# Projecting keys and later values two context chunks at a time, with 64-row tiles for the low part of the last weight rows

## The edit

- In each pair the keys are projected in steps 1, 3, 5 and 7 for two chunks (8 and 0, 1 and 2, 3 and 4, 5 and 6) and in step 8 for chunk 7. The four 128-row products of both chunks come first; then the product with `wkrl` is made with the 64 rows of the high part alone, once for each chunk. The high part of the last context rows lies in rows 64 to 127 of `cr` in even chunks and in rows 0 to 63 in odd ones and in chunk 8. The product of low by low is dropped for these chunks.
- The values of the second half of the heads are made in the same way, two groups at a time, in steps 4, 6 and 8 of pair 1 and step 0 of pair 2; chunk 8 follows unpaired in step 2.
- The looks of a chunk come one step later than before; those of chunks 6 and 7 are both in step 8.
- The units whose maxima TensorE subtracts (DIRECT), so that VectorE leaves them out, are units 4, 8, 12, 16 and 17 of pairs 0 and 2 in place of 2, 6, 10 and 14. Unit 17 has one tile of 64 keys.
- The first projections (pair 0's keys and the first half's values) stay one chunk at a time; their last context rows arrive by one transfer for each chunk.

In the diff below the same substitution of names on ScalarE, in the table that hands out banks, and in the first conversion of the context is left out.

```diff
-DIRECT = {p * NU + 2 * g for p in (0, 2) for g in (1, 3, 5, 7)}
+DIRECT = {p * NU + j for p in (0, 2) for j in (4, 8, 12, 16, 17)}
 VG = [(_jt, min(_jt + 2, JT)) for _jt in range(0, JT, 2)]
 
 
     return range(2 * j, min(2 * j + 2, JT)), rows_of(2 * j)
 
 
+VORDER = [0, 2, 1, 3, 4, 6, 5, 7, 8, 10, 9, 11, 12, 14, 13, 15, 16, 17]
+VALUES_AT = {(1, 4): ((0, 2), (1, 3)), (1, 6): ((4, 6), (5, 7)), (1, 8): ((8, 10), (9, 11)), (2, 0): ((12, 14), (13, 15)),
+             (2, 2): ((16,), (17,))}
+KEYS_AT = {1: (8, 0), 3: (1, 2), 5: (3, 4), 7: (5, 6), 8: (7,)}
+LOOKS_AT = [((), ()), *((((c, 0),), ((c, 1),)) for c in (8, *range(6))), (((6, 0), (6, 1)), ((7, 0), (7, 1)))]
+
+
 def new_values(p, g):
 
-    c = p * NCH + g - NCH - 2
-    return (2 * c, 2 * c + 1) if 0 <= c < NCH else ()
-
-
-def next_chunk(g):
-
-    return (g - 1) % NCH
+    return VALUES_AT.get((p, g), ())
+
+
+def vplace(half, g):
+
+    return VORDER.index(g) if half else g
+
+
+def new_keys(g):
+
+    return KEYS_AT.get(g, ())
+
+
+def new_looks(g, part):
+
+    return LOOKS_AT[g][part]
+
+
+def rest_rows(c):
+
+    hi, lo = slice(0, REST), slice(REST, P)
+    return (hi, lo) if c & 1 or c == NCH - 1 else (lo, hi)
 
...
             def context_in(i):
                 a, b = RAW[i]
-                for part in range(2):
-                    rows = P if part == 0 else REST
-                    sp.dma_start(raw[0:rows, a:b, part, :],
-                                 ctxT[part * P:part * P + rows, a * CHUNK:b * CHUNK].rearrange(
-                                     "p (c k) -> p c k", k=CHUNK)).then_inc(raw_in[i], 16)
+                sp.dma_start(raw[:, a:b, 0, :],
+                             ctxT[0:P, a * CHUNK:b * CHUNK].rearrange("p (c k) -> p c k", k=CHUNK)).then_inc(raw_in[i], 16)
+                for c in range(a, b):
+                    sp.dma_start(raw[rest_rows(c)[0], c, 1, :],
+                                 ctxT[P:D_CTX, c * CHUNK:(c + 1) * CHUNK]).then_inc(raw_in[i], 16)
 
...
-                pool.tensor_tensor(cr[REST:P, cols], raw[0:REST, c, 1, :], cr[0:REST, cols].bitcast(F32),
+                hi, lo = rest_rows(c)
+                pool.tensor_tensor(cr[lo, cols], raw[hi, c, 1, :], cr[hi, cols].bitcast(F32),
                                    ALU.subtract).then_inc(crlo, 1)
 
...
-            def values(half, g):
-
-                a, b = VG[g]
-                ps = bank_free("values", half, g)
+            def values(half, *gs):
+
                 cols = slice(half * 4 * XD, (half + 1) * 4 * XD)
-                for jt in range(a, b):
-                    r = rows_of(jt)
-                    keys = slice(jt * P, jt * P + r)
-                    o = ps[0:r, (jt - a) * 256:(jt - a) * 256 + 256]
-                    terms = ((c1h, wv1h), (c1h, wv1l), (c1l, wv1h), (cr, wvrh), (cr, wvrl))
-                    for t, (s, w) in enumerate(terms):
-                        ins = mm(o, s[:, keys], w[:, cols], start=(t == 0), stop=(t == len(terms) - 1))
-                ins.then_inc(vp_done, 1)
-
-            def keys(p, c):
-
-                w = keys_of(c)
-                chunk = slice(c * CHUNK, c * CHUNK + w)
+                to = [bank_free("values", half, g) for g in gs]
+
+                def part(i, jt):
+                    r, at = rows_of(jt), (jt - VG[gs[i]][0]) * 256
+                    return to[i][0:r, at:at + 256], slice(jt * P, jt * P + r)
+
+                for i, g in enumerate(gs):
+                    terms = ((c1h, wv1h), (c1h, wv1l), (c1l, wv1h), (cr, wvrh), (cr, wvrl))[:6 - len(gs)]
+                    for n, jt in enumerate(range(*VG[g])):
+                        o, keys = part(i, jt)
+                        for t, (s, w) in enumerate(terms):
+                            ins = mm(o, s[:, keys], w[:, cols], start=(t == 0 and (n == 0 or len(gs) == 1)), stop=(t == 4))
+                    if len(gs) == 1:
+                        ins.then_inc(vp_done, 1)
+                if len(gs) > 1:
+                    for n in range(2):
+                        for i, g in enumerate(gs):
+                            jt = VG[g][0] + n
+                            o, keys = part(i, jt)
+                            hi = rest_rows(jt // 4)[0]
+                            ins = mm(o, cr[hi, keys], wvrl[hi, cols], start=False, stop=(n == 1))
+                            if n == 1:
+                                ins.then_inc(vp_done, 1)
+
+            def keys(p, *cs):
+
                 cols = slice(p * P, (p + 1) * P)
-                ps = bank_free("keys", p, c)
-                terms = ((wk1h, c1h), (wk1h, c1l), (wk1l, c1h), (wkrh, cr), (wkrl, cr))
-                for t, (s, m) in enumerate(terms):
-                    ins = mm(ps[:, 0:w], s[:, cols], m[:, chunk], start=(t == 0), stop=(t == len(terms) - 1))
-                ins.then_inc(kp_done, 1)
+                for c in cs:
+                    w, chunk = keys_of(c), slice(c * CHUNK, c * CHUNK + keys_of(c))
+                    ps = bank_free("keys", p, c)
+                    terms = ((wk1h, c1h), (wk1h, c1l), (wk1l, c1h), (wkrh, cr), (wkrl, cr))[:6 - len(cs)]
+                    for t, (s, m) in enumerate(terms):
+                        ins = mm(ps[:, 0:w], s[:, cols], m[:, chunk], start=(t == 0), stop=(t == 4))
+                    if len(cs) == 1:
+                        ins.then_inc(kp_done, 1)
+                if len(cs) > 1:
+                    for c in cs:
+                        w, chunk, hi = keys_of(c), slice(c * CHUNK, c * CHUNK + keys_of(c)), rest_rows(c)[0]
+                        mm(bank_at["keys", p, c][:, 0:w], wkrl[hi, cols], cr[hi, chunk], start=False, stop=True).then_inc(kp_done, 1)
 
...
                     if ahead:
-                        keys_lo(p + 1, next_chunk(g))
-                    if ahead and p and g == 0:
-                        look_max(p + 1, next_chunk(g), 0)
-                        look_max(p + 1, next_chunk(g), 1)
+                        for c in new_keys(g):
+                            keys_lo(p + 1, c)
                     if u not in DIRECT:
                         sub_unit(u)
-                    if ahead and not (p and g == 0):
-                        look_max(p + 1, next_chunk(g), 0)
-                        look_max(p + 1, next_chunk(g), 1)
+                    if ahead:
+                        for c, qt in new_looks(g, 0):
+                            look_max(p + 1, c, 2 * qt)
+                            look_max(p + 1, c, 2 * qt + 1)
                     if p and 3 <= g < 7:
                         invert(p - 1, g - 3)
                     if ahead:
-                        look_max(p + 1, next_chunk(g), 2)
-                        look_max(p + 1, next_chunk(g), 3)
-                    sub_unit(u + 1)
+                        for c, qt in new_looks(g, 1):
+                            look_max(p + 1, c, 2 * qt)
+                            look_max(p + 1, c, 2 * qt + 1)
+                    if u + 1 not in DIRECT:
+                        sub_unit(u + 1)
...
-                    if ahead:
-                        keys(p + 1, next_chunk(g))
-                    for i in new_values(p, g):
-                        values(1, i)
+                    if ahead and new_keys(g):
+                        keys(p + 1, *new_keys(g))
+                    for gs in new_values(p, g):
+                        values(1, *gs)
                     scores(u)
                     if ahead:
-                        looks(p + 1, next_chunk(g), 0)
+                        for c, qt in new_looks(g, 0):
+                            looks(p + 1, c, qt)
                     if p and g == 0:
                         spread_max(p)
                     if ahead and p and g == 2:
                     if u and (ahead or g == 0):
                         attend_chunk(*before(p, g))
                     if ahead:
-                        looks(p + 1, next_chunk(g), 1)
+                        for c, qt in new_looks(g, 1):
+                            looks(p + 1, c, qt)
                     scores(u + 1)
                     if g == 2 and not ahead:
                         spread_den(p - 1)
```

More of the change, by code:

```diff
@@ L375, in perceiver @@
                 if ahead:
-                    takes(("keys", p + 1, next_chunk(g)), klo, place(p + 1, next_chunk(g)) + 1)
-                for i in new_values(p, g):
-                    takes(("values", 1, i), vp_out, len(VG) + i + 1)
+                    for c in new_keys(g):
+                        takes(("keys", p + 1, c), klo, place(p + 1, c) + 1)
+                for gs in new_values(p, g):
+                    for i in gs:
+                        takes(("values", 1, i), vp_out, len(VG) + vplace(1, i) + 1)
                 takes_scores(p * NU + 2 * g)
                 if ahead:
-                    takes_looks(p + 1, next_chunk(g), 0)
+                    for c, qt in new_looks(g, 0):
+                        takes_looks(p + 1, c, qt)
                 if p and g == 0:
@@ L386, in perceiver @@
                 if ahead:
```

(25 more changed lines are left out.)

## The computation

```python
ctx = jnp.concatenate([context, prompt_ctx, img_ctx], axis=1)   # 4416 x 192
k = ctx @ w_k                                                   # 192 x 512: 8 heads of 64
v = ctx @ w_v
sim = jnp.einsum('bhid,bhjd->bhij', qh, kh) * SCALE
attn = jax.nn.softmax(sim, axis=-1)
out = jnp.einsum('bhij,bhjd->bhid', attn, vh)
```

## Where the time went without the edit

| | |
|---|---|
| time, median of 3 runs | 431.34 us (431.21 to 431.49) |
| profiled execution: its time, its span | 432.55 us, 430.6 us |
| granted TensorE clock, mean | 1.00 |
| PE busy | 416.5 us (97%) |
| PEld busy (weight loads) | 338.3 us (79%) |
| DVE busy | 323.4 us (75%) |
| ACT busy | 239.4 us (56%) |
| POOL busy | 175.7 us (41%) |
| share of PE in the chain that ended last | 88% |

### One profiled run, no edit

One profiled execution on the slowest core, in us unless ns is written; L12 is line 12 of the kernel. 1 busy time (PEld: TensorE's weight loads), 2 busy tenths in 40 slices (PEclk: granted clock), 3 DMA queues, 4 the chain that ended last, 5 costly groups with the idle time before them and its releaser, 6 DMA issues.

```text
span 430.6 us, 9065 instructions
## 1 busy us (share of the span) xinstructions
PE 416.5 (97%) x3595; PEld 338.3 (79%) x3595; DVE 323.4 (75%) x598; ACT 239.4 (56%) x452; POOL 175.7 (41%) x103
## 2 busy tenths in 40 slices
PE   9899999999999999999999899999899999999997
PEld 7688766666677887877666666477689999999997
DVE  4678628888967869658999667458459899998883
ACT  4766365444555454454444656434657867777651
POOL 1456004888665665726888678803200000000000
PEclk9999999999999999999999999999999999999999
DMA  7992000000000000000000000599001645650000
GB/s 237 236 268 77 0 2 2 2 1 2 2 2 2 0 2 2 0 21 32 2 2 0 2 2 2 182 306 381 7 2 49 216 152 209 209 207 2 2 2 25
DMA packets 18345, 30.63 MB, mean 71 GB/s; under 512 B 2368, under 2 KB 13888, under 8 KB 18304
## 3 DMA queue, kind: packets, MB, share of 16 engines
q1 hardware_dynamic: 18176, 29.79, 21.7%
q0 software_dynamic: 128, 0.26, 0.3%
HBM read 29.79 MB, written 0.26 MB: 70 GB/s over the span
## 4 chain that ended last, share of the span: by engine, by line
PE 88%; DVE 4%; DMA 4%; ACT 2%; issue 1%; POOL 1%; SPq 0%; DVEq 0%; POOLq 0%
PE bank L1339 14%; PE bank L1324 12%; PE bank L1233 10%; PE bank L1222 9%; PE bank L1553 6%; PE bank L1558 6%; PE bank L1554 6%; PE bank L1243 5%; DMA raw<-ctxT 4%; PE bank L1576 3%; PE bank L1575 3%; PE bank L1578 3%; PE bank L1417 2%; DVE ering L932 1%; PE bank L1365 1%
## 5 line engine op out<-in xcount | busy, mean ns | idle before, releaser
L888 DVE TENSOR_REDUCE mx<-bank 128x1 f32<-128x512 f32 (+1 forms) x144 | 87.5, 658 | 22.4 <-PE bank L1243 22.1
L932 DVE TENSOR_TENSOR ering<-bank,mb 128x512 f32<-128x512 f32 (+1 forms) x128 | 79.2, 663 | 23.9 <-PE bank L1324 19.2
L695 ACT ACTIVATE ering<-ering 128x512 f32<-128x512 f32 (+1 forms) x128 | 74.2, 614 | 26.3 <-DVE ering L932 26.2
L561 POOL TENSOR_TENSOR esum<-esum,ering 128x1024 f32<-128x1024 f32 (+1 forms) x32 | 74.4, 2326 | 15.3 <-ACT ering L695 12.4
L561 POOL TENSOR_TENSOR esum_odd<-esum_odd,ering 128x1024 f32<-128x1024 f32 (+1 forms) x26 | 60.9, 2344 | 28.0 <-ACT ering L695 26.6
L1339 PE MATMUL bank<-ering,v 128*64 128x256 f32 (+1 forms) x560 | 68.7, 386 | 2.0 <-ACT pvs L709 2.0
L1324 PE MATMUL bank<-qh,ks 64*128 64x256 f32 (+1 forms) x560 | 64.2, 289 | 0.9 <-DVE ering L932 0.8
L648 ACT ACTIVATE ks<-bank 128x512 fp32r<-128x512 f32 (+1 forms) x36 | 20.9, 579 | 72.0 <-PE bank L1233 72.0
L1339 PEld LDWEIGHTS bank<-ering,v 128*64 128x64 f32 (+1 forms) x560 | 37.2, 136 | 25.2 <-issue 5.2
L1324 PEld LDWEIGHTS bank<-qh,ks 64*128 64x128 f32 (+1 forms) x560 | 48.0, 184 | 10.4 <-issue 7.9
L1553 PE MATMUL bank<-xh,gu_l 128*128 128x256 f32 x180 | 47.2, 284 | 0.0
(11 more groups left out here) (212 smaller groups left out, 886.0 us busy)
## 6 DMA issues: line engine op xcount, KB each, us to landing
wgu<-exp_wgu SPq DMA_DIRECT2D x8, 1408.0 KB, 6.2
wd<-exp_wd SPq DMA_DIRECT2D x8, 640.0 KB, 7.4
wdt_s<-wdT SPq DMA_DIRECT2D x3, 1024.0 KB, 9.7
raw<-ctxT SPq DMA_DIRECT2D x3, 512.0 KB, 7.4
wgu<-base_wgu SPq DMA_DIRECT2D x1, 1408.0 KB, 5.9
raw<-ctxT SPq DMA_DIRECT2D x5, 256.0 KB, 8.0
wd<-exp_wd SPq DMA_DIRECT2D x16, 64.0 KB, 7.2
wd<-base_wd SPq DMA_DIRECT2D x1, 640.0 KB, 9.2
```

The costliest lines, as they stand in the source:

```text
L561: pool.tensor_tensor(acc_e, acc_e, ering[n % RING][0:r, :, part, :], ALU.add).then_inc(summed, 1)
L695: act.activation(e, e, ACT.Exp, scale=XD ** -0.5).then_inc(e_ready, 1)
L888: dve.tensor_reduce(mx[:, k, c:c + 1], bank_at["look", p, c, k][:, 0:keys_of(c)], AX_X, ALU.max).then_inc(pr_max, 1)
L932: dve.tensor_tensor(ering[u % RING][0:r, h, 0:n, :], bank_at["scores", u, h][0:r, 0:n * T].rearrange("p (n t) -> p n t", n=n), top_of, ALU ...
```

## Timing with the edit

| | before | changed |
|---|---|---|
| time, median (all runs) | 431.28 us (431.21 to 431.49) | 439.69 us (439.15 to 441.61) |
| profiled execution: its time, its span | 432.55, 430.6 us | 439.52, 437.5 us |
| PE busy | 416.5 us (97%) | 415.0 us (95%) |
| PEld busy | 338.3 us | 333.0 us |
| DVE, ACT, POOL busy | 323.4, 239.4, 175.7 us | 322.3, 240.4, 175.6 us |

A forecast was written before the change was run, and what follows sets the result against it. TensorE was taken as the bound. Savings of 2.5 (keys), 1.9 (values) and 1.2 us (stops), less 0.4 us for direct units, gave 5.2 us; 1.7 us of waits left 3.5 us: 427.8 us, range 425.6 to 431.2 us.

The forecast's parts named there:

- TensorE bounds the stretch: Between 184.00 and 229.90 us TensorE is busy 45.74 of 45.90 us, so work taken from it should shorten the time.
- The new waits, 1.7 us: Waits on VectorE's eight looks in step 8 and ScalarE's two conversions before the exponentials: about 1.7 us given back.
- this way to the other side: Looks and doubled keys hold banks and exponentials: 9 us of TensorE waits, about 435 us; chance of slower 0.09.
- The ends of a pair: Step 8: eight looks give VectorE 5.3 us of work in a row just before the maxima are wanted.
- One slot saved for two 64-row products: Keys and values: two 64-row products replacing two full ones run as one, saving 0.23 us or 0.12 us each time.
- for the keys, 2.5 us of the forecast: Twelve doubled key steps in three pairs: nine save 0.23 us and three about 0.15 us, 2.5 us in all.
- For the values, 1.9 us of the forecast: Eight doubled value groups save two slots of 0.12 us each, 1.9 us in all.
- Fewer stops to project keys, 1.2 us: TensorE stops twelve times fewer to project keys, each with a restart estimated at 0.1 us: 1.2 us.
- the work term: TensorE's work over the whole change: 5.2 us less, from keys, values and fewer stops, minus 0.4 us for direct units.

## Review

### Why the prediction was wrong

The prediction said 427.8 us, a gain of 3.5 us: 5.2 us less work for TensorE, of which 1.7 us are given back in waits. The time was 439.69 us, 8.4 us longer than before. The main cause is that the keys of two chunks are projected in one step (a doubled step) and none in the next, which bunches the work of VectorE and ScalarE behind them. With the keys alone put back to one chunk in a step, over all 128 rows, and everything else as changed, the kernel took 433.7 us, 6.0 us less; about 4.0 of these belong to the doubling itself and 2.0 to the 64-row products in it. With the values put back too it took 431.1 us, the time before (ratio 0.999, 0.9977 to 1.0003).

- **TensorE bounds the stretch.** Right before the change, where it was busy for 45.74 of 45.90 us, and wrong after it. The reading took VectorE's share, 38.70 of 45.90 us, for slack. It was slack only as long as VectorE's work came evenly, once in a step. In the changed kernel a doubled key block, the conversion, two low parts, a subtraction, four maxima, a subtraction, exponentials, weighted values, looks and scores form a closed ring of 12.17 us in pair 0, where two steps took 11.30 us before, all of it TensorE's work.
- **The new waits, 1.7 us.** This is the step that failed. In two steps of pair 0 alone TensorE waited some 1.5 us: 1.0 us in the weighted values of the step without keys, and in the doubled one 0.2 us in the weighted values and 0.2 us around the looks (the rough products for the maxima of the next pair of heads). The prediction had named this way to the other side, exponentials and banks held too long, with 9 us of waits, and gave it too small a chance. Two tests bear on the row of VectorE's work. Three units of scores whose maxima TensorE subtracts in VectorE's place, moved from the steps without keys to the doubled steps with the same work in all, brought the time to 436.1 us, 3.6 us less. Taking one subtraction ahead of two maxima brought it to 442.0 us: the exponentials came in time, and TensorE waited 1.20 us for a bank instead.
- **The ends of a pair.** The prediction feared the eight maxima of step 8. On their own they cost no measurable time: the kernel with the late looks and single keys and values was as fast as before.
- **One slot saved for two 64-row products.** Two of them do run as one, and for the keys, 2.5 us of the forecast, the slot was saved: a doubled block with its scores took 2.65 us, and 2.88 us with full products. For the values, 1.9 us of the forecast, the sum left out the change between 128-row and 64-row products, about 0.2 us each time. A block of four value groups with its scores became 0.1 us shorter where 0.48 us were counted (4.98 us for the four groups against two times 2.48 us before), so about 0.4 us of the 1.9 are left for four blocks.
- **Fewer stops to project keys, 1.2 us.** Each of the twelve was put at 0.1 us. Where scores stand on both sides of the keys, as in pair 0, a stop costs two changes of tiling, 0.4 us. This and the saved slot took TensorE's work in two steps of pair 0 from 11.30 to about 10.7 us (an estimate from the starts), so the work term was not too large there; the waits took more than all of it.
- **The tiles in this order.** With full 128-row products in the same order the time was 437.7 us, 2.0 us less than with tiles, and a second pair of kernels with another order of VectorE gave 2.0 us again. The prediction gave this no term. The two tiles of a pair end together, so ScalarE got the first chunk 0.23 us later after the start of the block (2.59 against 2.36 us), and the looks of that chunk then waited for it. All later links of the ring are equally long in both kernels, and the distance between two doubled blocks is 12.16 against 11.95 us. That the 2.0 us come through this handover is read from the traces and not isolated by a run.
- **The values.** The prediction gave their grouping no cost. Four groups in one step and none in the next cost 2.6 us (433.7 against 431.1 us). In one step of pair 1 that is left without values TensorE waits for a bank that VectorE still reads and for an exponential (0.65 and 0.26 us), and in pair 2 it waits 1.1 us for ScalarE's copy of the weighted values of the pair before.

### What to carry to other kernels

An engine that is busy 84% of a stretch is no slack for a neighbour's work in bursts: when two steps are merged, write down the ring from the merged block through the other engines and back, add the starts, and compare it with the bounding engine's work for the same two steps. A pair of side-by-side tiles saves only what is left after the changes of tiling around it: next to the scores, which already used that tiling, the whole 0.23 us, and between full products 0.1 of 0.48 us. Two results that used to come one after the other and now come together delay the first, which costs time when the consumer waits for it.

### What the runs showed of the hardware

- A change between 128-row and 64-row products cost about 0.2 us, in either direction: the last product ahead of it took 0.21 us from start to start and the first one behind it 0.22 us, where 0.12 us is usual for 256 columns.
- Two 64-row products of 512 columns side by side took 0.34 us from their start to the next product's right behind a change of tiling (88.98 to 89.32), and 0.24 us inside a run of 64-row products (two such pairs took 0.57 us in the changed kernel, 108.41 to 108.98, the second of them ahead of a change), against 0.23 us for one full product of 512 columns in a dense run.
- Between the start of the last pair of key products and the start of ScalarE's conversion lay 0.53 us for 64-row tiles and 0.43 us for full products (88.98 to 89.51, 88.56 to 88.99).
